# Attention loops of four images in place of six, four buffers for every ring, and the maxima's rows sent from ScalarE's queue

## The diff under test

Loops of both attention passes hold four steps in place of six, and every ring has four places: `res` and `parts` grow from 3 to 4, stacks, tokens and values shrink from 6 to 4. SyncE's step now loads the stacks of image c - 1 first, then the tokens of c - 2, then stores c - 7. The three rows of the maxima of image c - 3 are issued by ScalarE, after its fourth exponential. GpSimd spreads the values first, and makes the maxima's parts ahead of the second half of the keys' parts. The head stays 8 steps and the tail 7, so that the loop takes 30 turns in place of 20.

```diff
@@ -430,7 +426,7 @@
 
 
 def attend_pass(nc, n, A, scr, causal):
-    R = 6
+    R = 4
     DEPTH = 7
     X = "c_" if causal else "a_"
     qk_in, tv_in = (scr["qk2"], scr["tv2"]) if causal else (scr["qk1"], scr["tv1"])
...
@@ -451,7 +447,7 @@
         hTh = m.sb(X + "hTh", [CH, 2, SP], F32R)
         hTl = m.sb(X + "hTl", [CH, 2, SP], F32R)
         ident = m.sb(X + "ident", [128, 128])
-        res = m.sb(X + "res", [TT, 3, 2, 2, D])
+        res = m.sb(X + "res", [TT, R, 2, 2, D])
         W = D if causal else 3 * D
         w = m.sb(X + "w", [CH, 2, W])
         wh = m.sb(X + "wh", [CH, 2, W], F32R)
...
@@ -466,7 +462,7 @@
             rest = m.sb(X + "rest", [CH, 2, SP])
             kf = m.sb(X + "kf", [CH, 2, SP])
             krest = m.sb(X + "krest", [CH, 2, SP])
-            parts = m.sb(X + "parts", [CH, 3, 2, 2, PARTS, SP], BF16)
+            parts = m.sb(X + "parts", [CH, R, 2, 2, PARTS, SP], BF16)
 
         sq = [m.ps(f"{X}sq{i}", [TT, 2, SP]) for i in range(2)]
         sk = [m.ps(f"{X}sk{i}", [TT, 2, 512]) for i in range(2)]
...
@@ -545,44 +541,40 @@
                 sp.dma_start(bout[:, 0], A["bout"]).then_inc(const, 16)
 
             def step(c):
-                b = c - 3
+                b = c - 1
                 if b.inside(n):
-                    sp.wait_ge(max_low.sem, max_low.at(b))
+                    sp.wait_ge(scored_k.sem, scored_k.at(b - R))
+                    at = 0
                     for a in range(PARTS):
-                        sp.dma_start(qs[STACK + a:STACK + a + 1, b.place], mxp[:, b.parity, a]).then_inc(max_in_place.of(b), 16)
+                        rows = slice(at, at + (PARTS - a) * DH)
+                        at = rows.stop
+                        for i, (stack, of) in enumerate(((qs, slice(0, PARTS - a)), (ks, slice(a, PARTS)))):
+                            sp.dma_start(stack[rows, b.place].rearrange("r (c h) s -> r c (h s)", c=2),
+                                         qk_in[b.number, i, :, of].rearrange("c a (d h) s -> (a d) c (h s)",
+                                                                             d=DH)).then_inc(qk_in_place.of(b), 16)
+                if b.is_number(0):
+                    sp.dma_start(w[:], A["wout" if causal else "wqkv2"].rearrange("(c p) d -> p c d", p=CH)).then_inc(weighed, 16)
+                b = c - 2
+                if b.inside(n):
+                    sp.wait_ge(added.sem, added.at(b - R))
+                    sp.wait_ge(v_spread.sem, v_spread.at(b - R))
+                    for rows in SHARES:
+                        sp.dma_start(tv[rows, b.place], tv_in[b.number, rows]).then_inc(tv_in_place.of(b), 16)
                 b = c - 7
                 if b.inside(n):
                     sp.wait_ge(finished.sem, finished.at(b))
                     if causal:
                         for rows in SHARES:
                             sp.dma_start(scr["h_pre"][b.number].rearrange("(t p) d -> p t d", p=TT)[rows],
-                                         res[rows, b.third, 0]).then_inc(stored.of(b), 16)
+                                         res[rows, b.place, 0]).then_inc(stored.of(b), 16)
                     else:
                         sp.wait_ge(added.sem, added.at(b))
                         for rows in SHARES:
-                            sp.dma_start(scr["tv2"][b.number, rows], res[rows, b.third]).then_inc(stored.of(b), 16)
+                            sp.dma_start(scr["tv2"][b.number, rows], res[rows, b.place]).then_inc(stored.of(b), 16)
                         sp.wait_ge(q_low.sem, q_low.at(b))
                         sp.wait_ge(k_low.sem, k_low.at(b))
                         sp.dma_start(scr["qk2"][b.number].rearrange("i c a p s -> p (i c a) s"),
-                                     parts[:, b.third].rearrange("p i c a s -> p (i c a) s")).then_inc(stored.of(b), 16)
-                b = c - 1
-                if b.inside(n):
-                    sp.wait_ge(added.sem, added.at(b - R))
-                    sp.wait_ge(v_spread.sem, v_spread.at(b - R))
-                    for rows in SHARES:
-                        sp.dma_start(tv[rows, b.place], tv_in[b.number, rows]).then_inc(tv_in_place.of(b), 16)
-                if c.inside(n):
-                    sp.wait_ge(scored_k.sem, scored_k.at(c - R))
-                    at = 0
-                    for a in range(PARTS):
-                        rows = slice(at, at + (PARTS - a) * DH)
-                        at = rows.stop
-                        for i, (stack, of) in enumerate(((qs, slice(0, PARTS - a)), (ks, slice(a, PARTS)))):
-                            sp.dma_start(stack[rows, c.place].rearrange("r (c h) s -> r c (h s)", c=2),
-                                         qk_in[c.number, i, :, of].rearrange("c a (d h) s -> (a d) c (h s)",
-                                                                             d=DH)).then_inc(qk_in_place.of(c), 16)
-                if c.is_number(1):
-                    sp.dma_start(w[:], A["wout" if causal else "wqkv2"].rearrange("(c p) d -> p c d", p=CH)).then_inc(weighed, 16)
+                                     parts[:, b.place].rearrange("p i c a s -> p (i c a) s")).then_inc(stored.of(b), 16)
             pipeline(sp, n, DEPTH, R, step)
             for i in range(n - R, n):
                 sp.wait_ge(stored.of(Image(i // R, i % R, R)), stored.at(Image(i // R, i % R, R)))
...
@@ -639,21 +631,24 @@
 
             def step(c):
                 b3, b4, b5, b6, b7 = (c - s for s in (3, 4, 5, 6, 7))
+                if b3.inside(n):
+                    spread(b3)
                 if b7.inside(n) and not causal:
-                    high, mid, low = (parts[:, b7.third, 1, :, place_of(1, a)] for a in range(PARTS))
+                    high, mid, low = (parts[:, b7.place, 1, :, place_of(1, a)] for a in range(PARTS))
                     pool.wait_ge(k_copied.sem, k_copied.at(b7))
-                    pool.wait_ge(stored.of(b7 - 3), stored.at(b7 - 3))
+                    pool.wait_ge(stored.of(b7 - R), stored.at(b7 - R))
                     m.hold(pool)
                     pool.tensor_copy(high, kf[:]).then_inc(k_high.sem, 1)
                     pool.wait_ge(k_high.sem, k_high.at(b7))
                     pool.tensor_tensor(krest[:], kf[:], high, ALU.subtract).then_inc(k_rest.sem, 1)
+                if b3.inside(n) and not causal:
+                    max_parts(b3)
+                if b7.inside(n) and not causal:
                     pool.wait_ge(k_rest.sem, k_rest.at(b7))
                     m.hold(pool)
                     pool.tensor_copy(mid, krest[:]).then_inc(k_mid.sem, 1)
                     pool.wait_ge(k_mid.sem, k_mid.at(b7))
                     pool.tensor_tensor(low, krest[:], mid, ALU.subtract).then_inc(k_low.sem, 1)
-                if b3.inside(n):
-                    spread(b3)
                 if causal:
                     if b4.inside(n):
                         cut_later(b4, 0)
...
@@ -664,17 +659,15 @@
                         cut_later(b4, 2)
                         cut_later(b4, 3)
                     if b5.inside(n):
-                        pool.wait_ge(stored.of(b5 - 3), stored.at(b5 - 3))
+                        pool.wait_ge(stored.of(b5 - R), stored.at(b5 - R))
                         pool.wait_ge(tv_in_place.of(b5), tv_in_place.at(b5))
-                        pool.tensor_tensor(res[:, b5.third, 1], tv[:, b5.place, 0], bout2[:], ALU.add).then_inc(added.sem, 1)
+                        pool.tensor_tensor(res[:, b5.place, 1], tv[:, b5.place, 0], bout2[:], ALU.add).then_inc(added.sem, 1)
                     if b4.inside(n):
                         cut_later(b4, 4)
                         cut_later(b4, 5)
                 else:
-                    if b3.inside(n):
-                        max_parts(b3)
                     if b6.inside(n):
-                        mid, low = (parts[:, b6.third, 0, :, place_of(0, a)] for a in (1, 2))
+                        mid, low = (parts[:, b6.place, 0, :, place_of(0, a)] for a in (1, 2))
                         pool.wait_ge(q_rest.sem, q_rest.at(b6))
                         m.hold(pool)
                         pool.tensor_copy(mid, rest[:]).then_inc(q_mid.sem, 1)
...
@@ -723,13 +716,18 @@
                         nc.scalar.activation(mxn[:, b3.parity], mxT, ACT.Copy, scale=-1.0).then_inc(max_copied.sem, 1)
                     if b6.inside(n) and not causal:
                         if k == 2:
-                            act.wait_ge(stored.of(b6 - 3), stored.at(b6 - 3))
+                            act.wait_ge(stored.of(b6 - R), stored.at(b6 - R))
                             act.wait_ge(q_done.sem, q_done.at(b6))
-                            split_high(nc.scalar, parts[:, b6.third, 0, :, place_of(0, 0)], onT, SCALES[0]).then_inc(q_high.sem, 1)
+                            split_high(nc.scalar, parts[:, b6.place, 0, :, place_of(0, 0)], onT, SCALES[0]).then_inc(q_high.sem, 1)
                         if k == 4:
```

(22 more changed lines are left out.)

## What the kernel has to compute

```python
tokens = jnp.einsum('npi,di->npd', patches, W_map) + b_map          # x: (128, 3, 224, 224); 197 tokens of 192
...
q = jnp.einsum('bshd,hed->bshe', xh, Wq) + bq[None, None]           # 12 heads of 16
k = jnp.einsum('bshd,hed->bshe', xh, Wk) + bk[None, None]
v = jnp.einsum('bshd,hed->bshe', xh, Wv) + bv[None, None]
att = jax.nn.softmax(jnp.einsum('bshd,bthd->bhst', q, k) / jnp.sqrt(jnp.float32(D_HEAD)), axis=-1)
return tokens + jnp.einsum('bhst,bthd->bshd', att, v).reshape(n, SEQ, HIDDEN_D)
...
qkv = (x @ W_qkv).reshape(Bx, Sx, 3, H, D).transpose(2, 0, 3, 1, 4)
att = jnp.einsum('bhxd,bhyd->bhxy', q, k) * SCALE
att = jnp.where(causal_mask[None, None], att, -jnp.inf)
att = jax.nn.softmax(att, axis=-1)
out = jnp.einsum('bhxy,bhyd->bhxd', att, v)
return out.transpose(0, 2, 1, 3).reshape(Bx, Sx, H * D) @ W_out + b_out
...
h = _L0_tok_ref(...)
h = _layernorm(h + _L0_attn_ref(h, ...), axis=-1)
h = _layernorm(h + _L0_ffn_ref(h, ...), axis=-1)
```

## Baseline

| | |
|---|---|
| median of 3 runs | 5327.99 us |
| profiled execution | 5325.97 us |
| its span | 5324.3 us |
| TensorE busy | 4662.9 us (88%) |
| VectorE, ScalarE, GpSimd busy | 57%, 52%, 51% |
| mean granted TensorE clock | 0.916 |
| instruction queue (q8), whole span | 406 packets, 6.65 MB |
| instruction queue, 1548.15 to 1632.08 us, one turn of the first attention's loop | 10 packets, 0.16 MB |
| instruction queue, 3569.84 to 3643.2 us, one turn of the causal loop | 9 packets, 0.15 MB |
| instruction queue, 4420 to 4700 us, route pass (74 images stored in it, loop turns of 8) | none |
| TensorE's waits in 1000 to 2800 us: a_sk, released by issue | 102.5 us, 19 times |
| the same, a_work, released by issue | 46.4 us, 19 times |

### Profiler output for the unedited kernel

How to read it: one execution, slowest core, us unless ns; L and a number is a source line. 1 busy time by engine, 2 the same in 40 slices (tenths; PEclk the granted TensorE clock), 3 DMA queues, 4 the chain that set the end, 5 groups by cost and what they waited for, 6 DMA issues and landing times. The chain is left out here.

```text
span 5324.3 us, 160684 instructions
## 1 busy us (share of the span) xinstructions
PE 4662.9 (88%) x48311; PEld 4013.0 (75%) x48311; DVE 3060.9 (57%) x8728; ACT 2746.4 (52%) x6788; POOL 2740.8 (51%) x4491
## 2 busy tenths in 40 slices
PE   8999998998988989889978888888888878889975
PEld 8999997777777777777766676766767756668963
DVE  4555554665655656556555565555555669990048
ACT  3444443565655656555634444444444457774446
POOL 3444444455555555555555554555545558881125
PEclk9999998899999989999988898889988989999975
DMA  6888887676767767677655555555545523338988
GB/s 173 203 201 203 203 200 178 140 148 141 154 139 147 151 140 155 138 144 152 141 126 111 116 117 111 111 116 117 115 108 115 111 73 93 93 88 233 276 240 259
DMA packets 698290, 795.93 MB, mean 149 GB/s; under 512 B 367345, under 2 KB 519887, under 8 KB 697840
## 3 DMA queue, kind: packets, MB, share of 16 engines
q1 hardware_dynamic: 697840, 788.92, 64.3%
HBM read 519.30 MB, written 265.72 MB: 147 GB/s over the span
## 5 line engine op out<-in xcount | busy, mean ns | idle before, releaser
L772 DVE TENSOR_REDUCE a_mx<-a_sq 99x2 f32<-99x394 f32 x1536 | 797.5, 560 | 531.9 <-PE a_sq L823 531.6
L772 DVE TENSOR_REDUCE c_mx<-c_sq 99x2 f32<-99x198 f32 (+1 forms) x1536 | 645.1, 459 | 441.0 <-PE c_sq L823 440.7
L715 ACT ACTIVATE a_ex<-a_sk 99x792 f32<-99x792 f32 (+1 forms) x768 | 638.2, 831 | 234.8 <-PE a_sk L845 189.1
L637 POOL TENSOR_SCALAR_AFFINE_SELECT c_ex<-c_ex 99x396 f32<-99x396 f32 (+1 forms) x768 | 420.6, 548 | 621.2 <-ACT c_ex L715 621.1
L715 ACT ACTIVATE c_ex<-c_sk 99x792 f32<-99x792 f32 (+1 forms) x768 | 511.3, 666 | 372.4 <-PE c_sk L839 212.8
L383 PE MATMUL e_tokp<-e_wmap,e_ptT 128*99 128x192 f32 x3072 | 544.1, 327 | 20.9 <-DVE e_cvar L336 20.9
L845 PE MATMUL a_sk<-a_qs,a_ks 99*99 99x198 bf16 (+1 forms) x3072 | 428.8, 263 | 104.4 <-issue 102.5
L383 PEld LDWEIGHTS e_tokp<-e_wmap,e_ptT 128*99 128x99 f32 x3072 | 483.1, 167 | 21.4 <-issue 20.9
L823 PE MATMUL a_sq<-a_ks,a_qs 96*99 96x198 bf16 x3072 | 457.9, 263 | 31.9 <-DMA a_ks<-scr_qk 17.2
L845 PEld LDWEIGHTS a_sk<-a_qs,a_ks 99*99 99x99 bf16 (+1 forms) x3072 | 302.1, 131 | 235.6 <-issue 234.5
L823 PE MATMUL c_sq<-c_ks,c_qs 96*99 96x99 bf16 (+1 forms) x3072 | 444.4, 241 | 0.0
(11 more groups left out here) (196 smaller groups left out, 11859.0 us busy)
## 6 DMA issues: line engine op xcount, KB each, us to landing
e_ptT<-in_x SPq DMA_DIRECT2D x128, 594.0 KB
x_w<-in_fc SPq DMA_DIRECT2D x128, 576.0 KB, 5.7
scr_qk<-e_parts SPq DMA_DIRECT2D x128, 445.5 KB
scr_qk<-a_parts SPq DMA_DIRECT2D x128, 445.5 KB
scr_tv<-e_tv SPq DMA_DIRECT2D x128, 288.0 KB
a_tv<-scr_tv SPq DMA_DIRECT2D x128, 288.0 KB
scr_tv<-a_res SPq DMA_DIRECT2D x128, 288.0 KB
c_tv<-scr_tv SPq DMA_DIRECT2D x128, 288.0 KB
```

The costliest lines, as they stand in the source:

```text
L637: pool.affine_select(block_of, block_of, pattern=[[0, G], [1, TT]], compare_op=ALU.is_ge, fill=0.0, base=0, channel_multiplier=-1).then_in ...
L715: nc.scalar.activation(to, of, ACT.Exp).then_inc(exped.sem, 1)
L772: nc.vector.reduce_max(mx[:, b2.parity, qt, h:h + 2], sq[f % 2][:, :, 0:width], AX.X).then_inc(maxed.sem, 1)
```

## A guess before measuring

Both attention passes were taken as bound by TensorE and by what happens between loop turns. Saved turn ends and an allowance for sends and stack loads gave 5328 - 464 + 36 = 4900 us, range 4840 to 5240.

## Timing with the edit

New time over old: 0.9521, so faster.

The changed kernel takes 5073.47 us (median) against 5328.98 us before: a ratio of 0.9521, 95% interval 0.95 to 0.9542, 255 us less. Its profiled execution has a span of 5074.8 us and a mean granted clock of 0.957 (0.916 before).

What follows compares the result with a forecast made beforehand.

Steps and rivals of the forecast that it cites:

- The saving of 464 us: Both attention loops: shorter bodies stay on the chip, so 20 turn ends a pass vanish, 20 x (12.35 + 10.84) = 464 us.
- The half clock: Turn ends of both attention passes: gap plus half-clock stretch counted as one cost, 12.35 us (first) and 10.84 us (causal).
- The 36 us for ScalarE's sends: ScalarE's stream, both attention passes: three sends an image, 2.35 us of issue, mostly slack; 36 us allowed, including later stack loads.
- The later stack loads: Both attention passes: stack loads start later, a cost counted within the 36 us allowed over 256 images.
- The rival: Both attention loops: shorter bodies still loaded anew, 10 more turn ends add 232 us, about 5560 us; slower given 0.20.

## Afterwards

### Why the prediction was right, and what it undersized

It forecast 4900 us from two terms: 464 us saved as the gaps at the turns' ends vanish, and 36 us given back by the row sends in ScalarE's stream. The measured 5073 us lie in its range of 4840 to 5240, with the first term nearly right and the second more than four times too small. The range held because it reached 340 us above the point; it was not drawn from a bound on the second term, so that part is luck.

**The main cause.** The kernel is faster because the bodies of the two attention loops became short enough for TensorE's code to stay on the chip between turns. Before, one turn held six images, and at its end TensorE stood in two gaps, and its clock went to half speed for some 13 us. TensorE's waits before, 1000 to 2400 us:

```profile
PE a_sk L845 <- issue: 91.9, 17, 6.2
PE a_work L918 <- issue: 40.6, 17, 3.5
```

Neither has an engine or a transfer behind it, and the instruction queue brought nine to ten packets of 16 KB a turn. That this code is TensorE's is inferred: the queue bears no engine's name, but it is TensorE that stands with nothing to wait for, and a causal turn had 792 matmuls with 792 weight loads against 108 operations of VectorE. With four images a turn the queue moves 40 packets in the whole program in place of 406, and these gaps are gone. With the whole change but SyncE sending the rows, the kernel took 4911.7 us against 5332.6, so the shorter loops, with the rings and the order of loads that go with them, are worth 420 us. When that kernel's bodies were then lengthened to eight steps on the same four buffers, the packets (372) and the gaps came back and it took about 5164 us (0.9706 of the kernel before). There were half as many branches and the same buffers, so the body's length does it, not the branch, nor the number of buffers.

**The saving of 464 us** was sized from one turn of each pass, 12.35 and 10.84 us at its end. Over all images, from the mean distance of two images before to that with four steps and SyncE sending, it is 127 x (13.62 - 11.92) = 215 us in the first attention and 127 x (12.16 - 10.49) = 212 us in the causal pass, so 427 us; 10.8 and 10.6 us a turn's end. The turn read in the first attention was a costlier one than the mean. The mechanism was right, and the size 9% high.

**The half clock belongs to the gap.** The prediction took gap and slow stretch as one cost, from a turn's length less its images, and that was right: counting only what the waits show, (91.9 + 40.6) / 17 = 7.8 us, would have missed 3 of the 10.8 us. Busy time by window of the kernel before, across a turn's end (TensorE's busy time and matmuls come first, the clock is the third figure from the end):

```profile
1548.00:1552.00 4.00, 0.16 (x2) 0.00 (x0) 0.00 (x0) 0.48 (x1) 1.76 (x3) 0.92 1.04 193
1552.00:1556.00 4.00, 1.72 (x9) 1.39 (x9) 1.04 (x2) 0.83 (x1) 0.00 (x0) 0.50 0.85 160
1556.00:1560.00 4.00, 2.06 (x19) 1.00 (x19) 0.57 (x1) 0.48 (x1) 0.00 (x0) 0.50 0.00 1
1560.00:1564.00 4.00, 4.00 (x27) 3.85 (x24) 1.99 (x5) 2.09 (x4) 1.04 (x3) 0.50 0.02 4
1564.00:1568.00 4.00, 4.00 (x45) 3.35 (x44) 2.17 (x5) 1.94 (x5) 1.62 (x4) 0.88 0.02 4
1568.00:1572.00 4.00, 3.90 (x49) 3.33 (x49) 2.39 (x7) 2.41 (x4) 2.94 (x4) 1.00 0.88 198
```

TensorE stands first and is then fully busy at 0.50 (1.2 GHz) with 27 matmuls where a window at 1.00 (2.4 GHz) has 49. In the changed kernel the clock is 1.00 in all windows read inside the two loops.

**The 36 us for ScalarE's sends** is the step that was mis-sized. ScalarE was busy half of the time, and the prediction let this slack stand for a bound. With the sends moved back to SyncE and nothing else changed, the kernel took 160 us less, 4911.7 us. Three sends hold ScalarE's stream for 2.25 to 2.65 us of a step, in one piece, right ahead of results that TensorE waits for. TensorE waits 0.49 us an image for the copy of sums in the causal pass (the step grows by 0.40). In the first attention TensorE comes 0.29 us late to the work behind that copy, and another 0.35 us late to the next key scores, as the rows, issued behind the fourth exponential, land after TensorE wants them. A mean busy share says nothing on that; the slack that counts is the one between a given instruction of ScalarE and its reader on TensorE. The trace of before had it. These are ScalarE's fourth exponential and what follows it:

```profile
1506.85 0.83 ACT L715 ACTIVATE a_ex<-a_sk 98x792 f32<-98x792 f32 x1
1507.88 0.83 ACT L715 ACTIVATE a_ex<-a_sk 99x792 f32<-99x792 f32 x1 [0.20 <-PE a_sk L845]
1509.65 0.50 ACT L732 ACTIVATE a_kf<-a_work 96x396 f32<-96x396 f32 x1 [0.94 <-PE a_work L875]
1510.49 0.32 ACT L700 COPY a_ot<-a_pvp 128x198 f32<-128x198 f32 x1 [0.34 <-PE a_pvp L860]
```

Up to the copy of sums (`a_ot`) ScalarE idled 0.20 + 0.94 + 0.34 = 1.48 us, and 2.35 us of issue were to go in before it.

**The later stack loads**, which the prediction counted into the same 36 us, cost nothing that shows: with rings of four and SyncE sending rows the profile lists no wait of TensorE in 1400 us of the first attention, and none for a stack in 900 us of the causal pass.

**The rival**, that the shorter bodies are still loaded anew and 30 turn ends cost 232 us more, was given 0.20 and did not come about. The rows could bound it only loosely: the longest body seen to stay had 230 matmuls, the new one 577. The Trainium skill (Runtime: NRT & Kernel Launch, Instruction fetch mechanics) says that a taken branch whose target isn't in the current window of two pages, of 256 instructions each, waits for that page to be fetched. The trace agrees on the stall: gaps and packets come together or not at all. It differs on the window, and the measurement decides: the body of 577 matmuls and as many weight loads is longer than two such pages, yet it repeats with 2 packets in 1400 us and without the gaps.

### What to carry to other kernels

Look at the instruction queue's packets inside a loop's steady state: if they recur every turn together with gaps at the turn's start that the profile puts down to "issue" (no engine and no transfer behind them), try a shorter body, and count the slow-clock stretch behind the gap as part of its price. Rings then have to shrink with the body or be indexed apart from it. Before moving DMA issues to a compute engine, find the next instruction of that engine that the bounding engine reads and compare its slack with the whole issue time; the idle share of the engine does not answer this. When a change has two parts, try each alone: here the loops were worth 420 us and the sends from ScalarE cost 160.

### What the runs showed of the hardware

- A loop body of 792 matmuls with as many weight loads (causal pass before) is loaded again in every turn with 9 packets of 16 KB; one of 577 and as many (first attention after) stays. The limit lies between. The trace records 188 further TensorE instructions in that causal turn (register arithmetic, semaphores, the branch), so 1772 in all. The Trainium skill (Runtime: NRT & Kernel Launch, Instruction fetch mechanics) gives TensorE room for 2048 instructions; here a body below that number is loaded again, so the measurement sets a lower limit for loops.
- The code does not come in one burst at the turn's end. From 1503 to 1539 us, inside a turn before, the instruction queue moved 4 packets and TensorE stood for none of them; it stood only at the turn's start.
- The gap comes in two parts, 91.9 / 17 = 5.4 us at the turn's first instruction and 40.6 / 17 = 2.4 us nine matmuls on.
- Small transfers on a queue of their own are not fast for that: in the kernel before with only the row sends moved to ScalarE, rows of 4.6 KB kept TensorE waiting 93.8 us in 1400, and it could use one set only 8 to 10 us after its issue.
